# Third shared gate ahead of the last ranks, word reads after the last shared product, first slot loads ahead of the second shared copy, 39 slots

**Profiler page.** How to read it: one execution, slowest core, us unless ns; L and a number is a source line. 1 busy time by engine, 2 the same in 40 slices (tenths; PEclk the granted TensorE clock), 3 DMA queues, 4 the chain that set the end, 5 groups by cost and what they waited for, 6 DMA issues and landing times.

```text
span 496.1 us, 11748 instructions
## 1 busy us (share of the span) xinstructions
PE 456.6 (92%) x4033; PEld 405.2 (82%) x4033; DVE 345.8 (70%) x875; ACT 260.2 (52%) x518; POOL 274.4 (55%) x299
## 2 busy tenths in 40 slices
PE   6797788999999999999989894999899899999996
PEld 3686677888889888888878784989897689898886
DVE  5787898888888888888888666577664635354422
ACT  4664566756656665766443313375653444444443
POOL 5779889897979799898747770000003260707000
PEclk9888999999999999999988978799999999999999
DMA  7661008347290901010103223556623120313101
GB/s 241 141 202 34 1 2 279 114 155 238 82 309 16 344 31 32 0 32 3 34 28 125 104 106 96 175 177 222 206 98 96 53 74 31 103 35 100 37 8 42
DMA packets 51663, 52.17 MB, mean 105 GB/s; under 512 B 6692, under 2 KB 49062, under 8 KB 51624
## 3 DMA queue, kind: packets, MB, share of 16 engines
q1 hardware_dynamic: 47428, 42.46, 27.0%
q0 software_dynamic: 3072, 8.39, 5.2%
q10 hardware_dynamic: 1124, 0.81, 0.6%
HBM read 22.03 MB, written 29.62 MB: 104 GB/s over the span
## 4 chain that ended last, share of the span: by engine, by line
PE 60%; DVE 14%; POOL 11%; issue 8%; ACT 4%; DMA 2%; SPq 1%; DVEq 0%; POOLq 0%; ACTq 0%
PE bank L339 9%; PE bank L340 8%; PE bank L341 8%; PE bank L344 6%; PE bank L345 5%; PE bank L1767 3%; POOL rn L616 2%; POOL sim L611 2%; PE bank L1533 2%; PE bank L1468 2%; POOL pr L596 2%; POOL wu_l L583 2%; ACT oT_h L771 2%; PE bank L1498 2%; DVE den L1109 2%
## 5 line engine op out<-in xcount | busy, mean ns | idle before, releaser
L640 POOL DMA_INDIRECT yg<-slot_y,yrow x32 | 34.3, 1071 | 126.0 <-DMA slot_y<-yb 81.1
L616 POOL TENSOR_TENSOR rn<-sc,half 128x6 f32<-128x6 f32 (+1 forms) x48 | 60.1, 1274 | 3.1 <-DVE sc L1084 2.0
L1333 DVE TENSOR_TENSOR hl<-hw,hh 128x512 fp32r<-128x512 f32 x32 | 22.2, 693 | 55.8 <-ACT hw L904 55.8
L902 ACT ACTIVATE hh<-bank,late 128x512 fp32r<-128x512 f32 x32 | 22.0, 688 | 52.2 <-PE bank L1767 42.0
L344 PE MATMUL bank<-wout_h,oT_h 128*128 128x256 f32 x128 | 33.9, 301 | 5.0 <-DVE oT_l L1095 5.0
L596 POOL TENSOR_TENSOR pr<-pe,rden 128x1024 f32<-128x1024 f32 x16 | 30.5, 1904 | 13.0 <-DVE rden L1112 12.2
L339 PE MATMUL bank<-wqkv_h,xnT_h 128*128 128x384 f32 x96 | 35.8, 372 | 1.2 <-DVE wqkv_l L932 0.6
L632 POOL DMA_INDIRECT slot_x<-xs,posi x32 | 31.1, 971 | 10.0 <-issue 9.7
L611 POOL TENSOR_TENSOR sim<-sim,mx 128x1040 f32<-128x1040 f32 x16 | 30.9, 1934 | 9.9 <-DVE mx L1073 9.8
L579 POOL TENSOR_TENSOR biasm<-bias,mneg 128x1040 f32<-128x1040 f32 x16 | 35.7, 2233 | 0.1
L1081 DVE TENSOR_REDUCE ss<-sq 128x6 f32<-128x384 f32 (+1 forms) x48 | 25.3, 527 | 12.5 <-ACT sq L756 12.4
(11 more groups left out here) (327 smaller groups left out, 1556.6 us busy)
## 6 DMA issues: line engine op xcount, KB each, us to landing
slot_x<-zrow SPq DMA_DIRECT2D x4, 4352.0 KB, 14.5
slot_y<-yb SPq DMA_DIRECT2D x20, 256.0 KB, 2.3
xq<-slot_x SPq DMA_DIRECT2D x36, 128.0 KB, 2.2
fstage<-in_f_W SPq DMA_DIRECT2D x4, 512.0 KB, 4.9
out<-p_all SPq DMA_DIRECT2D x8, 256.0 KB, 2.2
raw_out<-in_c_Wout SPq DMA_DIRECT2D x2, 512.0 KB, 8.1
xs<-in_x SPq DMA_DIRECT2D x1, 1024.0 KB, 9.1
stage<-in_m_wgate SPq DMA_DIRECT2D x8, 128.0 KB, 2.1
```

What stands on the lines that cost most here:

```text
L616: e.tensor_tensor(rn[:, lo:hi], sc[:, lo:hi], half[:, lo:hi], ALU.pow).then_inc(sems['rn'], 1)
L640: e.indirect_dma_start(out=yg[:, g % 2, r, t, :], out_offset=None, in_=ydram.ap()[:, :], in_offset=bass.IndirectOffsetOnAxis(ap=yrow[:, g ...
```

**Starting point.**

- time, median of 3 runs: 503.56 us
- the profiled execution's own time: 497.93 us
- its span: 496.1 us
- mean granted clock: 0.966
- TensorE busy: 456.6 us (92%), 4033 matmuls
- VectorE busy: 345.8 us (70%)
- ScalarE busy: 260.2 us (52%)
- GpSimd busy: 274.4 us (55%)
- chain that ended last: PE 60%, DVE 14%, POOL 11%, issue 8%, ACT 4%, DMA 2%

**Computes.**

```python
scores = jax.nn.softmax(logits, axis=-1)
topk_w, topk_idx = jax.lax.top_k(scores, K)              # K = 2 of E = 8 experts
gp = _leaky(jnp.einsum('th,ehm->etm', x, w_gate))
up = jnp.einsum('th,ehm->etm', x, w_up)
y_all = jnp.einsum('etm,emh->eth', gp * up, w_down)
y_sel = y_all[topk_idx, jnp.arange(T)[:, None], :]
y = (y_sel * topk_w[..., None]).sum(1).reshape(b, s, h)
p = _leaky(hidden_states @ sw_gate) * (hidden_states @ sw_up) @ sw_down   # shared experts
y = y + p
```

**Change tried.** Four things. TensorE computes the gate of shared unit 2 before `ranks(3)`, its up before `down(0)`, and reads the words of `tab_w` into registers after `down(3)` and not before `down(2)`; the waits for the shared copies and the last unit's weights move behind the first two pairs' transposes. ScalarE issues its four first slot loads before its copies of the second group's shared output. VectorE builds `tab_row` after the product of unit 3, and makes `hl` of unit 3 before it splits the last expert's weights. And the last of the 40 slots is no longer computed: the last pair has one slot.

```diff
-        ydram = nc.dram_tensor('slot_y', (SLOTS * P, D), F32, kind='Internal')
+        ydram = nc.dram_tensor('slot_y', ((SLOTS - 1) * P, D), F32, kind='Internal')
...
+        MOST = SLOTS - 1
+
+        def in_pair(s):
+            return min(2, MOST - 2 * s)
...
             def load_slots(s):
                 e.wait_ge(sems['bx_t'], due(s - XQ + 1))
-                for t in range(2):
+                for t in range(in_pair(s)):
...
@@ ScalarE @@
             first_rows = [e.value_load(tab_row[0:1, 2 * s + 1:2 * s + 2], min_val=0, max_val=ROWS - P) for s in range(XQ)]
-            shared_out(1)
-
             e.wait_ge(sems['st_x'], 16 * 2 * NT)
             for s in range(XQ):
                 e.dma_start(xq[:, s, 1, :], xdram.ap()[bass.ds(first_rows[s], P), :]).then_inc(sems[f'ld_xq{s}'], 16)
+            shared_out(1)
...
@@ VectorE @@
             unit_lower(2)
-            slot_rows()
             unit_leak(3)
             unit_product(3)
+            slot_rows()
+            unit_lower(3)
             split_unit(U - 1)
-            unit_lower(3)
...
@@ TensorE @@
             up(1)
+            gate(2)
             ranks(3)
+            up(2)
             down(0)
-            gate(2)
-            up(2)
             gate(3)
             up(3)
             down(1)
+            down(2)
+            down(3)
             e.wait_ge(sems['tab'], 1)
             words = [e.value_load(tab_w[0:1, w:w + 1], min_val=0, max_val=E ** WORD - 1) for w in range(SLOTS // WORD)]
-            down(2)
-            down(3)
...
             def slot_transpose(s):
-                e.wait_ge(sems[f'ld_xq{s % XQ}'], 32 * (s // XQ + 1))
+                e.wait_ge(sems[f'ld_xq{s % XQ}'], 32 * (s // XQ) + 16 * in_pair(s))
                 e.wait_ge(sems['bxl'], due(s - 1))
-                for t in range(2):
+                for t in range(in_pair(s)):
...
             e.wait_ge(sems['hw'], EARLY)
-            e.wait_ge(sems['p'], 2 * (EARLY // NS))
-            e.wait_ge(sems['unit'], U)
             slot_transpose(0)
             for s in range(PAIRS2):
                 if s + 1 < PAIRS2:
                     slot_transpose(s + 1)
+                if s == 0:
+                    e.wait_ge(sems['p'], 2 * (EARLY // NS))
+                    e.wait_ge(sems['unit'], U)
                 slot_gate_up(s)
```

More of the change, by code:

```diff
@@ L422, in store_slots @@
                 e.wait_ge(sems['by'], due(s + 1))
-                e.dma_start(ydram.ap()[2 * s * P:2 * (s + 1) * P, :].rearrange('(t p) d -> p t d', p=P), yb[:, s % 2, :, :]).then_inc(sems[f'st_y{s % 2}'], 16)
+                e.dma_start(ydram.ap()[2 * s * P:(2 * s + in_pair(s)) * P, :].rearrange('(t p) d -> p t d', p=P), yb[:, s % 2, 0:in_pair(s), :]).then_inc(sems[f'st_y{s % 2}'], 16)
             e.wait_ge(sems['tab'], 2)
@@ L849, in slot_x @@
                 e.wait_ge(sems['bgu_t'], due(s - 1))
-                e.activation(bxT_h[:, s % 2, :, :, :].rearrange('p t k m -> p (t k m)'), bank[s % 2][:, :], ACT.Copy).then_inc(sems['bxh'], 1)
+                e.activation(bxT_h[:, s % 2, 0:in_pair(s), :, :].rearrange('p t k m -> p (t k m)'), bank[s % 2][:, 0:in_pair(s) * D], ACT.Copy).then_inc(sems['bxh'], 1)
             def slot_leak(s):
@@ L854, in slot_leak @@
                 e.wait_ge(sems['ba'], due(s))
-                e.activation(bg[:, :, :], bank[2 + s % 2][:, :].rearrange('p (t h m) -> p t h m', t=2, h=2)[:, :, 0, :], ACT.Copy, scale=0.01).then_inc(sems['bg'], 1)
+                e.activation(bg[:, 0:in_pair(s), :], bank[2 + s % 2][:, 0:in_pair(s) * D].rearrange('p (t h m) -> p t h m', h=2, m=M)[:, :, 0, :], ACT.Copy, scale=0.01).then_inc(sems['bg'], 1)
             def slot_h(s):
@@ L859, in slot_h @@
                 e.wait_ge(sems['bdn_t'], due(s - 1))
-                e.activation(bhT_h[:, s % 2, :, :], bank[4 + s % 2][:, 0:2 * P].rearrange('p (t m) -> p t m', t=2), ACT.Copy).then_inc(sems['bhh'], 1)
+                e.activation(bhT_h[:, s % 2, 0:in_pair(s), :], bank[4 + s % 2][:, 0:in_pair(s) * P].rearrange('p (t m) -> p t m', m=P), ACT.Copy).then_inc(sems['bhh'], 1)
             def slot_y(s):
@@ L864, in slot_y @@
                 e.wait_ge(sems[f'st_y{s % 2}'], 16 * (s // 2))
-                e.activation(yb[:, s % 2, :, :], bank[6 + s % 2][:, :].rearrange('p (t n) -> p t n', t=2), ACT.Copy).then_inc(sems['by'], 1)
+                e.activation(yb[:, s % 2, 0:in_pair(s), :], bank[6 + s % 2][:, 0:in_pair(s) * D].rearrange('p (t n) -> p t n', n=D), ACT.Copy).then_inc(sems['by'], 1)
             e.activation(b2hl[:, :], b2r[:, :], ACT.Copy).then_inc(sems['b2_h'], 1)
@@ L1275, in slot_xl @@
                 e.wait_ge(sems['bxh'], due(s + 1))
-                e.tensor_tensor(bxT_l[:, s % 2, :, :, :].rearrange('p t k m -> p (t k m)'), bank[s % 2][:, :], bxT_h[:, s % 2, :, :, :].rearrange('p t k m -> p (t k m)').bitcast(F32), ALU.subtract).then_inc(sems['bxl'], 1)
+                e.tensor_tensor(bxT_l[:, s % 2, 0:in_pair(s), :, :].rearrange('p t k m -> p (t k m)'), bank[s % 2][:, 0:in_pair(s) * D], bxT_h[:, s % 2, 0:in_pair(s), :, :].rearrange('p t k m -> p (t k m)').bitcast(F32), ALU.subtract).then_inc(sems['bxl'], 1)
             def slot_hidden(s):
-                halves = bank[2 + s % 2][:, :].rearrange('p (t h m) -> p t h m', t=2, h=2)
+                n = in_pair(s)
+                halves = bank[2 + s % 2][:, 0:n * D].rearrange('p (t h m) -> p t h m', h=2, m=M)
                 e.wait_ge(sems['bg'], due(s + 1))
                 e.wait_ge(sems['bh'], due(s))
-                e.scalar_tensor_tensor(ba[:, :, :], halves[:, :, 0, :], 1.0, bg[:, :, :], ALU.mult, ALU.max).then_inc(sems['ba'], 1)
+                e.scalar_tensor_tensor(ba[:, 0:n, :], halves[:, :, 0, :], 1.0, bg[:, 0:n, :], ALU.mult, ALU.max).then_inc(sems['ba'], 1)
                 e.wait_ge(sems['ba'], due(s + 1))
                 e.wait_ge(sems['bht_t'], due(s - 1))
-                e.tensor_tensor(bh[:, s % 2, :, :], ba[:, :, :], halves[:, :, 1, :], ALU.mult).then_inc(sems['bh'], 1)
+                e.tensor_tensor(bh[:, s % 2, 0:n, :], ba[:, 0:n, :], halves[:, :, 1, :], ALU.mult).then_inc(sems['bh'], 1)
             def slot_hl(s):
                 e.wait_ge(sems['bhh'], due(s + 1))
-                e.tensor_tensor(bhT_l[:, s % 2, :, :], bank[4 + s % 2][:, 0:2 * P].rearrange('p (t m) -> p t m', t=2), bhT_h[:, s % 2, :, :].bitcast(F32), ALU.subtract).then_inc(sems['bhl'], 1)
+                e.tensor_tensor(bhT_l[:, s % 2, 0:in_pair(s), :], bank[4 + s % 2][:, 0:in_pair(s) * P].rearrange('p (t m) -> p t m', m=P), bhT_h[:, s % 2, 0:in_pair(s), :].bitcast(F32), ALU.subtract).then_inc(sems['bhl'], 1)
             slot_xl(0)
```

**Estimate beforehand.** TensorE was taken as the bound once the pairs start, 9.77 us busy in 10. Gains of 3.8 and 1.4 us sum to 5.2, less a little for the first pairs, giving 498.4 us, range 494.5 to 502.8.

**After the run.** The edit saved 0.78% of the run time.

The changed kernel takes 495.56 us (median of 16 runs, 492.91 to 499.05) against 503.46 us (median of 16, 498.22 to 506.19) for the kernel before. The ratio of the undisturbed runs is 0.9922, 95% interval 0.9895 to 0.9948. So the kernel is faster, by 0.5 to 1.05% by the interval; the medians lie further apart, 7.9 us. The profiled execution took 495.23 us against 497.93, with a span of 493.5 us against 496.1.

The account below looks back on a forecast made before the run.

Parts of the forecast that it names:

- sum of 5.2 us: Total gain forecast: 3.8 us from earlier first transposes plus 1.4 us for one slot less, less a little for first pairs.
- The first transposes start late because ScalarE issues its half of the rows behind a copy.: Before the first slot: ScalarE issues its rows at 305.75 us, SyncE at 302.05; the change should bring them near together.
- 3.8 us gained at the first transposes.: Start of the pairs: first transposes predicted at about 304.2 us where they had started at 307.97, 3.8 us gained.
- the table was put 1 us earlier: Row table ahead of the slot loads: done at 299.40 us before, predicted to come perhaps 1 us earlier.
- The last shared product, put near 302 us: TensorE behind attention: the third gate pulls the shared products forward, so they end near 302 us.
- The gate fills the router wait.: TensorE behind attention: the third gate fills the 2.23 us wait for the router's last counts.
- It delays the last scatters by some 0.4 us.: The gate ahead of the ranks delays the last scatters some 0.4 us; they still end before the table is read.
- The word reads, about 2.5 us, stand behind the shared products but overlap the flight of the rows.: TensorE before the first slot: reads are about 2.5 of a 3.62 us wait; moved later, they overlap the rows' flight.
- One slot less is 1.4 us.: TensorE in the pairs: one slot less is twelve matmul instructions, at 84 in 10 us worth 1.4 us.
- The clock is the uncertain part.: Clock at 0.71 in 310 to 320 us: fewer waits may add 2 us or so; a 1.2 GHz stretch could cost 4.

**Why the prediction was right.**

The forecast was 498.4 us with a range of 494.5 to 502.8, and 495.56 was measured. Its direction and its mechanism, an earlier start of the slots plus one slot less, held; the part of the change that it named for the earlier start was mostly the wrong one. Its sum of 5.2 us is near the 6.28 us that the traces show behind attention in part by luck: the earlier start was over 1 us larger, and two effects that the sum left out, 0.87 us gained and 0.98 us given back, nearly cancel.

Distances in this section are counted from the mark, the start of the last pair of transposes of `x` behind attention, just ahead of the first instruction that the change moves.

**The main cause** of the gain is the place of the third gate. From the mark to the first FFN product, the change saves 6.28 us (116.49 to 110.21). With that gate, and the up product of its unit, alone put back in the changed kernel, 4.13 to 4.17 of these are lost, and the kernel took 498.68 us beside 494.29. ScalarE had queued its leak of unit 2 ahead of its copy of unit 1, so a gate that came late on TensorE, behind the router's ranks and the first down product, kept VectorE idle for 4.27 us; with the gate early that wait is 0.70 us, and the row table, the shared products and the slot loads all come sooner. The gate put back shows the 4.27 us again. The gate does not do it by itself: moved alone in the kernel of before it saved 2.62 us at the first pair and 2.36 us by the FFN (499.79 us, ratio 0.9963, 0.9923 to 1.0004, which is not clear of noise).

**"The first transposes start late because ScalarE issues its half of the rows behind a copy."** The wait was read rightly, the rows did come last, but the remedy was credited to the wrong edit. ScalarE's loads moved ahead of the copy in the kernel of before and nothing else gave 0.3 us at the first pair and lost 0.6 us by the FFN, ratio 1.0011 (0.9952 to 1.007), because TensorE then waited 2.23 us for the copy itself. With the copy put back ahead of the loads in the changed kernel only 0.2 us was lost at the first pair and 0.5 us by the FFN. The loads were late since the shared products were late. Those ended at 27.38; with the gate alone moved they ended at 24.67, and with the word reads behind them too, at 21.21.

**"3.8 us gained at the first transposes."** They came 5.59 us earlier, the first product of the pairs 4.93 us earlier. The term was too small mainly because the table was put 1 us earlier and came 2.37 us earlier: the prediction looked at TensorE's waits and did not follow ScalarE's and VectorE's program order back from the table to the gate. The last shared product, put near 302 us, which is 23.8 us behind the mark of that trace, ended at 21.21.

**"The gate fills the router wait."** It did in part: the gate is six matmuls, and the wait of 2.23 us shrank to 0.92. Behind the shorter wait the ranks and the gate ran at 2.4 GHz and took 2.02 us and not 3.48. **"It delays the last scatters by some 0.4 us."** It did not: the ranks start 7.35 us behind the mark and not 7.28, and the last scatter was issued at 18.43 and not 18.32.

**"The word reads, about 2.5 us, stand behind the shared products but overlap the flight of the rows."** The overlap is right, the size was low. With the reads put back where they were, TensorE stood still 4.49 us and not 1.22, so the reads cost 3.3 us there; its last shared products ran in part at 1.2 GHz and ended 3.4 us later, and yet only 0.25 to 0.3 us were lost by the FFN.

**"One slot less is 1.4 us."** Right: 34.71 us against 33.25 us from pair 16 to the FFN, 1.46 us.

**"The clock is the uncertain part."** It went the good way, by less than the 2 us named at the pairs. The granted clock in the 10 us behind the mark was 0.85 before and 1.00 after; the first pairs reached 2.4 GHz one pair sooner, and between the first products of pairs 1 and 2 there were 2.16 us and not 3.03: 0.87 us more. What brings these 0.87 us is open. TensorE's waits between the last shared product and the first product of pair 0 are no shorter (3.65 and 4.46 us in sum in the two traces of the changed kernel, 3.66 before). The distance between pairs 1 and 2 was 2.07 us with the gate put back, 2.18 with the copy put back and 2.08 with the reads put back, but 2.85 with the gate alone moved and 3.20 with the loads alone moved: no edit that was tried alone makes it or undoes it. The Trainium skill ("TensorE: Matmul & The Clock Gate", section "Wait — 56ns, not 53.3ns?") gives 426.7 ns from start to start for 512 columns at half rate and 215.7 ns at full; the traces have 0.43 us and 0.23 us for the gate's matmuls, which agrees with the first and is a little above the second.

**What was given back.** The gain at the pairs shrank from 5.8 to 4.8 us at about pair 14, where TensorE waited 1.21 us for its rows (1.12 us in the second trace of the changed kernel) and before only 0.23. In all eight traces this wait, 0.23 to 1.78 us, comes at the same pair, and two loads of 512 KB of FFN weights go out on SyncE's queue some 7 to 9 us ahead of it; that they hold up the rows was not tried. Then the sum closes: 4.93 at the first product, 0.87 at the clock of pair 1, 0.98 given back, 1.46 for the slot, 6.28 us.

**The measured time.** What the traces show behind attention, 6.3 us, lies between the two ways of comparing the timed runs: 0.9922 of 503.5 is 3.9 us, and the medians differ by 7.9 us. In the traces a large part of the spread lies ahead of the change: the mark at the end of attention lay at 278.17 to 283.07 us in eight traces, of kernels which all do the same up to there. Which wait of the attention part moves was not looked into, and the timed runs have no mark.

**What to carry to other kernels.**

When an engine waits at the start of a stage, follow each engine's program order back from what it waits for until an engine stands idle for a product that could have been made sooner: putting that one product back cost 4.1 us here, while moving the loads that were seen to be late gained 0.3 us at the first pair and nothing by the end of the stage. Where two edits remove the same delay, undoing one shows nearly nothing (0.2 and 0.6 us at the first pair here) and doing one alone may only uncover the next wait, so an edit has to be tried both ways. And compare traces from a mark just ahead of the change: counted from it, two executions of one program reached the next two stages within 0.04 us of each other, while their spans differed by 1.3 us.

**What the hardware showed that was not expected.**

Reading a table entry into a register is dear by its spacing, not by its own time. The tile view of the row table in the changed kernel (engine, operation, count, ns least, median and most, first and last start):

```profile
L417 SPq TENSOR_LOAD <-tab_row x35: 263/273/472, 300.6 to 356.1; - x35
L844 ACTq TENSOR_LOAD <-tab_row x4: 273/338/478, 300.7 to 302.9; - x4
```

One read takes about 0.3 us, but ScalarE's four start from 300.7 to 302.9, some 0.7 us apart, and between the end of the row table and the first slot load lie 2.67 us on SyncE, in the kernel before 2.65. That is half of the 5.35 us that now stand between VectorE's table and the first transposes. TensorE's five word reads are spaced alike: they cost it 3.3 us of standing still where a product comes directly behind them, and next to nothing where the rows are under way meanwhile.
